# Variance of attention units on VectorE by batch statistics from the projection's bank, and the multiplication ahead of the maxima

## The diff under test

In the self and cross stage (`f.fp8`) ScalarE no longer squares the units. At the end of the unit's own slot VectorE reads the bank (or the loaded keys) with four `bn_stats` of 128 columns, aggregates each with `bn_aggr`, and adds eps. GpSimd's power moves to the end of that slot too. The multiplication stands in the next slot, always ahead of the maxima. The first stage's attention (`f.biased`) is as it was.

```diff
--- before.py
+++ after.py
@@ -535,8 +535,7 @@
 
 
         h_tok_last = near("h_tok_last", 62, [P, NT, D])
-        last_sq = [near(f"last_sq{i}", 18 + 2 * i, [P, HALF]) for i in range(2)]
-        squares = {"l2x": sq, "l3x": last_sq}
+        unit_stats, unit_mv = near("unit_stats", 18, [P, 4, 6]), near("unit_mv", 19, [P, 4, 2])
         tile_w.append(near("tile_w15", 6, [P, n_w]))
         tile_w += more_w
         zero_rows = near("zero_rows", 22, [P, ROW])
@@ -739,7 +738,7 @@
 
         def unit_square(f, u):
 
-            return k_in[2] if u < f.ahead else squares[f.name][f.unit(u)[4] % 2]
+            return k_in[2] if u < f.ahead else sq[f.unit(u)[4] % 2]
 
         def query_piece(w, i):
 
@@ -1208,7 +1207,7 @@
                 for t in range(-8, f.end):
                     for g in f.heads_at(t - 1):
                         normalise(g)
-                    for u in f.normed_at(t - f.turn_lag + 1):
+                    for u in f.normed_at(t - f.turn_lag + 1) if f.biased else ():
                         if u >= f.ahead:
                             power(u)
                     if f.fp8:
@@ -1218,6 +1217,8 @@
                                     continue
                                 last_difference(4 * q + 2 * k)
                                 last_difference(4 * q + 2 * k + 1)
+                        for u in f.normed_at(t):
+                            power(u)
                     fill(t)
                     yield
 
@@ -2501,16 +2502,10 @@
 
                 def square(u):
                     r = f.unit(u)[4]
-                    if f.fp8 and f.loaded(u):
-                        g = len(L2X.loads) + f.loads.index(u)
-                        act_e.wait_ge(load_in[g % 3], 16 * (g // 3 + 1))
-                    elif f.fp8:
-                        act_e.wait_ge(s["proj_ready"], f.projected.index(u) + 1)
-                    else:
-                        act_e.wait_ge(s["raw_ready"], r + 1)
+                    act_e.wait_ge(s["raw_ready"], r + 1)
                     if r >= 2 or r and f.ahead:
                         act_e.wait_ge(s["stat_ready"], r - 1 if r >= 2 else 1)
-                    act_e.activation(unit_square(f, u)[:, :], raw_unit(f, u) if f.fp8 else unit_rows(f, u)[:, :],
+                    act_e.activation(unit_square(f, u)[:, :], unit_rows(f, u)[:, :],
                                      ACT.Square).then_inc(s["sq_ready"], 1)
 
                 def value(u):
@@ -2602,8 +2597,6 @@
                         for u in f.units_at(t):
                             if f.unit(u)[1] == "v":
                                 value(u)
-                            else:
-                                square(u)
                     fill(t)
                     yield
 
@@ -3357,8 +3350,26 @@
                     v.wait_ge(s["sq_ready"], r + 1)
                     squared = unit_square(f, u)[:, :].rearrange("p (h d) -> p h d", h=4)
                     link(v.tensor_reduce(usum[r % 2][:, :], squared, AX.X, ALU.add))
-                    v.tensor_scalar(uve[r % 2][:, :], usum[r % 2][:, :], 1.0 / P, 1e-6 if f.biased else EPS,
-                                    ALU.mult, ALU.add).then_inc(s["stat_ready"], 1)
+                    v.tensor_scalar(uve[r % 2][:, :], usum[r % 2][:, :], 1.0 / P, 1e-6, ALU.mult, ALU.add)\
+                        .then_inc(s["stat_ready"], 1)
+
+                def moments(u):
+
+                    r = f.unit(u)[4]
+                    if f.loaded(u):
+                        g = len(L2X.loads) + f.loads.index(u)
+                        v.wait_ge(load_in[g % 3], 16 * (g // 3 + 1))
+                    else:
+                        v.wait_ge(s["proj_ready"], f.projected.index(u) + 1)
+                    raw = raw_unit(f, u)
+                    for h in range(4):
+                        ins = v.bn_stats(unit_stats[:, h, :], raw[:, h * P:(h + 1) * P])
+                    link(ins)
+                    for h in range(4):
+                        ins = v.bn_aggr(unit_mv[:, h, :], unit_stats[:, h, :])
+                    link(ins)
+                    v.tensor_scalar(uve[r % 2][:, :], unit_mv[:, :, 1], EPS, None, ALU.add)\
+                        .then_inc(s["stat_ready"], 1)
 
                 def normalise(u):
 
@@ -3451,15 +3462,14 @@
                             if u >= f.ahead:
                                 biased(u)
                     for u in f.normed_at(t - f.turn_lag + 1):
-                        if u >= f.ahead:
+                        if f.fp8:
+                            normalise(u)
+                        elif u >= f.ahead:
                             mean_square(u)
-                    if not f.biased and 0 <= t < 2:
-                        for u in f.normed_at(t - f.turn_lag + 1):
-                            normalise(u)
                     ahead_of_maxima(t)
                     for g in f.heads_at(t):
                         maxima(g)
-                    if f.biased or not 0 <= t < 2:
+                    if f.biased:
                         for u in f.normed_at(t - f.turn_lag + 1):
                             if u >= f.ahead:
                                 normalise(u)
@@ -3469,6 +3479,8 @@
                                 round_step(q, 2 * k)
                                 round_step(q, 2 * k + 1)
                         source_steps(t)
+                        for u in f.normed_at(t):
+                            moments(u)
                     fill(t)
                     yield
```

## What the kernel has to compute

```python
def ln(x, w, b):                       # over one head's 128 features
    mu = mean(x); var = mean((x - mu) ** 2)
    return (x - mu) * rsqrt(var + 1e-5) * w + b

q = ln(fp8_linear(x, wq), qln_w, qln_b)      # [b, s, 16, 128]
k = ln(fp8_linear(x, wk), kln_w, kln_b)      # [b, s, 8, 128]
v = fp8_linear(x, wv)
o = softmax(q @ k.T / sqrt(128)) @ v         # per head; likewise with the cross keys
x = x + gate * fp8_linear(concat(o_self, o_cross), wproj)
```

## The kernel as it stood

| what | value |
|---|---|
| median of 3 runs | 1332.09 us (1331.35 to 1335.54) |
| span of the profiled execution | 1329.1 us |
| PE (TensorE) busy | 1250.3 us, 94% |
| DVE (VectorE) busy | 966.7 us, 73% |
| ACT (ScalarE) busy | 812.7 us, 61% |
| POOL (GpSimd) busy | 671.1 us, 50% |

### Its profile

The page is one execution under the profiler, slowest core; times in us unless marked ns, Lnnn a source line. Parts: engine busy times, 40 slices in busy tenths (PEclk is TensorE's granted clock), DMA queues, the critical chain, the costliest instruction groups (busy, mean ns, idle before and its releaser), DMA issues.

```text
span 1329.1 us, 23540 instructions
## 1 busy us (share of the span) xinstructions
PE 1250.3 (94%) x7122; PEld 1047.7 (79%) x7122; DVE 966.7 (73%) x2457; ACT 812.7 (61%) x2055; POOL 671.1 (50%) x720
## 2 busy tenths in 40 slices
PE   6999999999899999999999899999998999999895
PEld 3556888887588888888986678888887888888785
DVE  7997665677686878664765778787778787876744
ACT  6965222233676767665644776776777877785353
POOL 1111555553343435353433576567677766755453
PEclk9999999999999999999999999999999999999898
DMA  6224455452331321328653990002311100042383
GB/s 241 87 96 131 145 171 176 135 155 74 133 109 44 123 75 65 125 76 318 207 179 119 322 321 2 1 1 64 127 39 50 33 33 33 33 149 87 101 313 111
DMA packets 90139, 159.62 MB, mean 120 GB/s; under 512 B 9324, under 2 KB 50953, under 8 KB 89515
## 3 DMA queue, kind: packets, MB, share of 16 engines
q1 hardware_dynamic: 82811, 144.55, 32.9%
q0 software_dynamic: 6640, 12.67, 2.9%
q10 hardware_dynamic: 576, 1.05, 0.2%
HBM read 103.86 MB, written 58.17 MB: 122 GB/s over the span
## 4 chain that ended last, share of the span: by engine, by line
PE 57%; DVE 16%; issue 9%; POOL 6%; DMA 5%; ACT 5%; SPq 1%; ACTq 0%; POOLq 0%; DVEq 0%
PE ps L1657 9%; PE ps L1799 8%; PE ps L1772 7%; PE ps L1750 6%; PE ps L1817 6%; PE ps L1671 4%; PE ps L1782 4%; POOL urs L1186 3%; PE ps L1761 3%; PE ps L1494 3%; PE ps L2037 3%; DVE usum L3359 2%; DMA rows_out<-tile_y,tile_to 2%; DVE uve L3360 1%; ACT probs L2554 1%
## 5 line engine op out<-in xcount | busy, mean ns | idle before, releaser
L1193 POOL TENSOR_TENSOR probs<-probs,prec 128x512 f32<-128x512 f32 x192 | 202.1, 1053 | 274.3 <-DVE prec L3395 274.2
L2554 ACT ACTIVATE probs<-ps,nmax 128x256 f32<-128x256 f32 x384 | 178.9, 472 | 183.1 <-DVE nmax L3388 120.2
L1772 PE MATMUL ps<-k_feat,q_feat 128*128 128x256 f32 x768 | 197.7, 380 | 1.3 <-ACT probs L2554 0.7
L1799 PE MATMUL ps<-probs_t,v_tok 128*128 128x256 f32 x768 | 197.7, 380 | 0.2 <-ACT ob L2573 0.2
L1186 POOL TENSOR_TENSOR urs<-uve,neg_half 128x4 f32<-128x4 f32 x136 | 137.6, 1012 | 42.3 <-DVE uve L3360 31.2
L1772 PEld LDWEIGHTS ps<-k_feat,q_feat 128*128 128x128 f32 x768 | 135.9, 190 | 15.8 <-issue 3.1
L1799 PEld LDWEIGHTS ps<-probs_t,v_tok 128*128 128x128 f32 x768 | 130.9, 190 | 10.4 <-ACT probs_t L2563 0.4
L1782 PE MATMUL ps<-ident,probs 128*128 128x128 f32 x768 | 116.4, 274 | 17.8 <-ACT probs_t L2563 16.1
L1782 PEld LDWEIGHTS ps<-ident,probs 128*128 128x128 f32 x768 | 91.8, 140 | 52.3 <-issue 25.6
L2563 ACT ACTIVATE probs_t<-ps 128x512 f32<-128x512 f32 x192 | 115.6, 602 | 2.1 <-PE ps L1782 2.1
L2453 ACT ACTIVATE gated<-ps 128x512 f32<-128x512 f32 x48 | 28.7, 598 | 137.8 <-PE ps L1657 137.8
(11 more groups left out here) (498 smaller groups left out, 3404.2 us busy)
## 6 DMA issues: line engine op xcount, KB each, us to landing
rows_in<-zero_rows SPq DMA_DIRECT2D x3, 5200.0 KB, 35.9
mid_more_w<-in_l2f_w SPq DMA_DIRECT2D x14, 768.0 KB, 6.8
tile_w<-in_l3f_w SPq DMA_DIRECT2D x21, 385.5 KB, 6.5
mid_rows<-mid_zero SPq DMA_DIRECT2D x6, 1040.0 KB, 5.4
w<-in_l1f_w SPq DMA_DIRECT2D x24, 256.0 KB, 4.9
spread_w<-we_dram SPq DMA_DIRECT2D x16, 384.0 KB, 3.6
mid_w<-in_l2f_w SPq DMA_DIRECT2D x8, 768.0 KB, 7.1
kv_cross<-kv_out SPq DMA_DIRECT2D x20, 256.0 KB, 2.0
```

Of the source, the lines that this page charges most:

```text
L1193: pool.tensor_tensor(p3, p3, spread(prec[g % 3][:, :], [P, TB, S]), ALU.mult)\
L1772: mm = pe.matmul(ps[g % 2][:, j * S:(j + 1) * S], q_feat[:, h, j * P:(j + 1) * P], k_feat[:, kv, :], start=True, stop=True)
L1799: mm = pe.matmul(ps[6][:, 0:S], v_tok[:, tb, kv * P:(kv + 1) * P], probs_t[g % 2][:, tb, :], start=tb == 0, stop=tb == TB - 1)
L2554: ins = act_e.activation(probs[g % 4][:, j, :], ps[g % 2][:, j * S:(j + 1) * S], ACT.Exp, bias=nmax[g % 3][:, j:j + 1], **kw, accum_out=ps ...
```

## On the chip

New time over old: 1.0549, so slower.

The kernel with the change took 1407.68 us (median of 4 runs, 1405.8 to 1409.3) against 1331.72 us before: 76 us more, ratio 1.0549, 95% interval 1.0527 to 1.0571. The profiled execution spans 1404.1 us.

A forecast was written before the change was run, and what follows sets the result against it. VectorE was to become the bound of the self and cross stage: 410 + 96 + 91 = 597 us against 540, 57 us longer, taken as 63 for unrecovered idle time. Predicted 1395 us, range 1362 to 1425.

The forecast's parts named there:

- VectorE's wait for the power: Self and cross attention: multiplication ahead of the maxima, so VectorE idles about 0.95 us a unit, 91 us over 96 units.
- The price of the statistics: On VectorE, four statistics, four aggregations and a small operation: about 2.15 us against 1.15 removed, 96 us more in all.
- VectorE's spare time would take up most of the excess: Self and cross stage: VectorE's demand of 597 us against 540 makes it 57 us longer, 63 with idle time not recovered.
- Earlier banks and a lighter ScalarE don't help: Self and cross stage: banks freed earlier and less ScalarE work gain nothing, as VectorE is behind; no size given.

## Review

### Why the forecast had the right direction and nearly the right size, and which step failed

**The main cause is the order, with a 1.01 us power in it.** The attention of layer 3 runs in slots, one head a slot, and the change puts VectorE's multiplication of a unit ahead of the maxima, directly behind the statistics. GpSimd's power lies between statistics and multiplication, only a reciprocal of 0.17 us is left to fill it, and the maxima, on which ScalarE's exponentials and then TensorE wait, come after it all. Putting only the multiplication back behind the maxima brought the time from 1407.7 to 1370.0 us, so the order is 38 of the 73 us against the kernel before (1334.6 us in the same measurement). Taking only that wait out, with the inverse root left out of the multiplication and all else in its place, brought it to 1347.9 us; this also removed the wait that the kernel before had. Changing only this order in the kernel before made that 1420.8 us. The statistics by themselves, at the old place and in the old order, cost 21 us (1356.0), and moving statistics and power to the end of the projection's slot cost 14 us more (1370.0).

**VectorE's wait for the power: right.** The forecast was 0.95 us a unit and 91 us over 96 units. The trace has 1.05 us of idle time in a loaded slot, one in which VectorE multiplies a unit and takes the statistics of the next, and 91.7 us in the self and cross stage (layer 3's attention), against 52.4 before.

**The price of the statistics: mis-sized.** The forecast added 2.15 - 1.15 = 1.0 us a unit, 96 us. It summed recorded lengths. Those of the statistics (0.284 us) and aggregations (0.157 us) are near what it took; the last small operation took 0.183 us where it took 0.3 to 0.45, so the sum of lengths is 1.95 us. But independent instructions in a row overlap: four statistics take 0.88 us from first start to last end, four aggregations 0.38 us, and from the start of the first to the start of the next instruction behind them it is 1.42 us. That is 0.27 us more than the 1.15 us before, 26 us in all. With the statistics alone the kernel indeed lost 21 us, not 96. The 1.15 us themselves were in part a wait: the small operation behind the sum of squares had a median of 0.527 us. In 80 of 96 units it started while GpSimd was multiplying probabilities, and in 78 of these it ended together with that. With only the order changed it mostly started as that multiplication was ending, and its median was 0.170 us.

**VectorE's spare time would take up most of the excess: failed.** The forecast compared VectorE's demand of 597 us with a stretch of 540 us. That assumes that what it idles elsewhere can be filled, all but 6 us. It wasn't: idle time apart from the power's was 77.9 us before and 71.0 us after. The trace shows why: a slot's maxima can't run before its scores, and TensorE doesn't run ahead, since its transposes wait for a copy that ScalarE makes behind the exponentials. A loaded slot that grows from 4.35 to 5.15 us, from one head's maxima to the next, is therefore lost time, and the other slots gave little back. The excess of each loaded slot adds up: 40.7 us of busy time and 39.3 us of waiting against 6.9 us recovered. In the forecast the stage grew by 63 us, which lets some 72 us of other idle time be filled (96 + 91, less the 52.4 us already waited for the power, less 63); measured were 6.9. So the spare time was taken some 65 us too high and the statistics some 70 us, and some 14 us of instructions that grew longer beside GpSimd were not in the sum. These errors offset each other, and it is luck that the sum came out as near as 1395 us where 1407.7 was measured.

**Earlier banks and a lighter ScalarE don't help: right.** TensorE's wait for the multiplication fell from 9.9 to 5.8 us, while its wait for ScalarE's copy rose from 8.2 to 67.6 us. ScalarE lost 46.8 us of work in the stage, and the kernel with the statistics alone, which has ScalarE's squares gone as well, is still 21 us slower than the one before.

**What stays open.** Of the 40.7 us more of busy time on VectorE, some 26 us are the statistics against the sum of squares (0.27 us a unit). The rest is mainly instructions that grew longer beside GpSimd, see below: the multiplication of loaded keys took 22.4 us in all against 15.4, three rounding steps 53.8 against 46.1. No run took that cost away by itself. It also goes with the 14 us between the statistics at the slot's end (1370.0, VectorE 1017.2 us busy in all) and at their old place (1356.0, 990.3 us). How much TensorE's lower granted clock cost (0.98 in the stage, 1.00 before) stays open too; with the order alone changed the clock was 0.990 over the whole kernel, the same as before, and the kernel took 1420.8 us, so it isn't the main cause.

### What to carry to other kernels

In a pipeline of in-order engines, a result that another engine returns after 1 us, as the power here, needs 1 us of independent work between its request and its use; moving the use ahead of that work exposes the whole wait. Price a slot by its closed loop (here maxima to maxima, across engines), not by the busy share of a long stretch, since here the idle time of light slots wasn't lent to loaded ones (6.9 of 77.9 us). Price a run of small independent instructions from the start of the first to the start of what follows it (1.42 us here), not by the sum of their lengths (1.95 us). Before counting an instruction's length as saved, look whether it is work or a wait for another engine.

### What the runs showed of the hardware that was not expected

**VectorE beside GpSimd.** The multiplication of loaded keys, with both inputs in SBUF, had a median of 0.694 us before and 1.523 us after. In the new order it starts with GpSimd's multiplication of the probabilities:

```profile
996.61 1.03 POOL L1192 TENSOR_TENSOR probs<-probs,prec 128x512 f32<-128x512 f32 x1
996.66 1.53 DVE L3386 TENSOR_TENSOR uraw<-k_in,urs 128x512 f32<-128x512 f32 x1 [1.06 <-POOL urs L1185]
```

The same multiplication with its input in PSUM started at 872.03, 0.06 us behind GpSimd's at 871.97, and took its usual 0.69 us. The Trainium skill, page "SBUF — State Buffer", section "Who interferes with whom", says that a VectorE instruction with two SBUF inputs contends with a GpSimd instruction that reads SBUF, and one with at most one SBUF input, outside the two-port modes, doesn't. By that rule, the trace agrees on both, with 1.53 and 0.69 us.

The kernel before paid at another place. Its small operation behind the sum of squares ends with GpSimd's multiplication of the probabilities, here at 782.36 and 782.34:

```profile
781.30 1.04 POOL L1193 TENSOR_TENSOR probs<-probs,prec 128x512 f32<-128x512 f32 x1 [1.01 <-DVE prec L3395]
781.83 0.53 DVE L3360 TENSOR_SCALAR uve<-usum 128x4 f32<-128x4 f32 x1
```

It had a mean of 0.473 us there, 0.245 us in the kernel with only the order changed, and behind the aggregations of the changed kernel 0.183 us.

**Small instructions overlap.** Four statistics with a recorded length of 0.284 us each follow one another every 0.2 us (0.88 us for all four), and four aggregations of 0.157 us fit in 0.38 us.
